# Language-model tower on eight cores: scales of the last quad in two halves, and new instruction orders on four engines

**Profiler page.** How to read it: one execution, slowest core, us unless ns; L and a number is a source line. 1 busy time by engine, 2 the same in 40 slices (tenths; PEclk the granted TensorE clock), 3 DMA queues, 4 the chain that set the end, 5 groups by cost and what they waited for, 6 DMA issues and landing times.

```text
span 140.0 us, 2047 instructions; the slowest of 8 cores (136.2 to 140.0 us)
## 1 busy us (share of the span) xinstructions
PE 105.3 (75%) x600; PEld 70.3 (50%) x600; DVE 116.7 (83%) x333; ACT 102.8 (73%) x159; POOL 53.4 (38%) x58
## 2 busy tenths in 40 slices
PE   5930049014989760799999999999999999999900
PEld 5800048014756140233446466756687767868900
DVE  5819677959989968947689994989999899999973
ACT  3080368999999999964987977799899896778000
POOL 5778888840000400000060606118372207549150
PEclk9999999955599985556999999999999999999995
DMA  1878999760000000000015690075209864279435
GB/s 9 115 184 216 270 207 172 108 78 2 0 0 5 2 0 0 0 0 0 0 37 112 129 161 14 0 150 108 52 2 169 169 117 150 44 106 147 157 114 186
DMA packets 9075, 12.22 MB, mean 87 GB/s; under 512 B 932, under 2 KB 7464, under 8 KB 9064
## 3 DMA queue, kind: packets, MB, share of 16 engines
q0 software_dynamic: 4704, 7.34, 31.3%
q1 hardware_dynamic: 4360, 4.75, 12.5%
HBM read 4.75 MB, written 2.10 MB: 49 GB/s over the span
## 4 chain that ended last, share of the span: by engine, by line
PE 58%; ACT 19%; issue 7%; DMA 6%; DVE 6%; POOL 1%; DVEq 1%; POOLq 0%; ACTq 0%
PE H L1083 22%; PE O L1115 10%; PE X L1068 5%; PE X L1115 5%; DMA E<-table,idx 5%; PE T L998 3%; ACT bt L448 3%; PE O L1129 3%; PE X L1129 3%; PE X L1052 2%; ACT xb L438 2%; ACT xnT L431 2%; PE X L1064 2%; ACT acc L566 1%; ACT u_lo L555 1%
## 5 line engine op out<-in xcount | busy, mean ns | idle before, releaser
L503 ACT ACTIVATE gf<-H,b_eff,gelu_scale 128x512 f32<-128x512 f32 x32 | 24.6, 776 | 9.3 <-PE H L1083 8.9
L1083 PE MATMUL H<-x_hi,t 128*128 128x512 f16 x64 | 26.0, 406 | 4.4 <-issue 4.4
L1083 PE MATMUL H<-x_lo,t 128*128 128x512 f16 x64 | 25.9, 405 | 0.0
L774 DVE SCALAR_TENSOR_TENSOR u_lo<-gf,g_s,u_hi 128x512 f16<-128x512 f32 x32 | 23.0, 746 | 0.0
L998 PE MATMUL T<-ident,xn 128*128 128x128 f32 x64 | 10.3, 314 | 16.3 <-DVE xn L655 14.2
L367 POOL TENSOR_SCALAR rs<-mv 128x4 f32<-128x4 f32 x4 | 2.1, 532 | 42.3 <-DVE mv L621 42.3
L998 PEld LDWEIGHTS T<-ident,xn 128*128 128x128 f32 x64 | 8.5, 162 | 18.7 <-DVE xn L655 15.0
L512 ACT ACTIVATE u_hi<-gf,g_s 128x512 f16<-128x512 f32 x25 | 17.1, 716 | 0.0
L360 POOL DMA_INDIRECT E<-table,idx x10 | 15.6, 1562 | 3.4 <-issue 3.4
L527 ACT ACTIVATE sq<-gf 128x1024 f32<-128x1024 f32 x16 | 16.4, 1051 | 0.2
L1115 PE MATMUL O<-t,u_lo 128*128 128x258 f16 x64 | 14.8, 272 | 0.0
(11 more groups left out here) (162 smaller groups left out, 253.5 us busy)
## 6 DMA issues: line engine op xcount, KB each, us to landing
sq<-sq POOLq DMA_DIRECT2D x6, 512.0 KB, 4.8
E<-end_bias_b POOLq DMA_DIRECT2D x4, 512.0 KB, 5.6
out<-E SPq DMA_DIRECT2D x3, 512.0 KB, 3.7
sq<-w_t SPq DMA_DIRECT2D x2, 512.0 KB
acc<-w_t SPq DMA_DIRECT2D x4, 256.0 KB
mat<-mats SPq DMA_DIRECT2D x1, 384.0 KB, 6.9
E<-table,idx POOLq DMA_INDIRECT x16, 6.0
out<-E SPq DMA_DIRECT2D x1, 256.0 KB, 2.2
```

Of the source, the lines that this page charges most:

```text
L503: nc.scalar.activation(gf[:, m, :], H[m % 2][:, :], ACT.Gelu, scale=gelu_scale[:, :], bias=b1_eff[:, m:m + 1]).then_inc(gelu_done, 1)
L774: nc.vector.scalar_tensor_tensor(u_lo[:, g % 2, m, :], gf[:, m, :], g2_s[:, m:m + 1], u_hi[:, g % 2, m, :], ALU.mult, ALU.subtract).then_i ...
L1083: last = nc.tensor.matmul(H[m % 2][:, :], t1[:, k, m * P:(m + 1) * P], x[:, g % 2, k, :], start=(k == 0 and x is x_hi), stop=(k == KD - 1 ...
```

**Old kernel.**

- time, median of 3 runs: 141.58 us (141.49 to 144.15)
- the profiled execution: 141.69 us, span of the slowest core (core 2) 140.0 us
- spans of the eight cores: 136.2 to 140.0 us
- granted TensorE clock, means of the cores: 0.853 to 0.941
- busy: TensorE, VectorE, ScalarE, GpSimd: 75%, 83%, 73%, 38%
- ScalarE from 22 to 60 us: 36.66 us busy of 38
- TensorE from 60 to 120 us: 59.73 us busy of 60
- chain that ended last: TensorE 58%, ScalarE 19%, issue 7%, DMA 6%, VectorE 6%

**Computes.**

```python
# x: (8, 2048) tokens; D = 256, N = 64, hidden 1024
h = table[x] + tok_bias                              # gather of rows of 256 f32
n = layernorm(h)
Delta = softplus(n @ Wd.T + bd); dA = exp(A * Delta); B_t = n @ WB.T + bB
dB = (dA - 1) / (A + EPS) * B_t
Ct = exclusive cumprod of dA along the sequence
s = cumsum(dB / (Ct + EPS))                          # along the sequence
h = h + (Ct * Ct * s) @ Wo.T + bo
f = layer_norm(layernorm(h), ln1_g, ln1_b)
u = gelu(f @ ternary(w1).T + b1)                     # 256 -> 1024
h = h + layer_norm(u, ln2_g, ln2_b) @ ternary(w2).T + b2
```

**Modification.**

`hidden_scales` takes a first tile and a number of tiles. Quads 0 to 2 still do four tiles in one call; quad 3 does two calls of two tiles, and each `finish` waits for its own tile's scale rather than for the quad's. Beside that, the lists of all four engines are laid in another order: the gathers, the small constants at the start, the places of weight rounding and bias work, the split of the high parts between ScalarE (25 to 23) and VectorE (7 to 9), and the interleaving of first and second products. The lists hold the same calls otherwise.

```diff
@@ GpSimd
-            def hidden_scales(g):
+            def hidden_scales(g, first, tiles):
-                pool.wait_ge(var_done, g + 1)
-                nc.gpsimd.tensor_scalar(s_low[:, g, :], s_var[:, g, :], 0.0, US * US * LN_EPS * HID * HID, ALU.max,
-                                        ALU.add).then_inc(low_done, 1)
+                c, end = slice(first, first + tiles), g * QT + first + tiles
+                if first == 0:
+                    pool.wait_ge(var_done, g + 1)
+                    nc.gpsimd.tensor_scalar(s_low[:, g, :], s_var[:, g, :], 0.0, US * US * LN_EPS * HID * HID, ALU.max,
+                                            ALU.add).then_inc(low_done, 1)
                 pool.wait_ge(low_done, g + 1)
-                nc.gpsimd.tensor_tensor(s_rs[:, g, :], s_low[:, g, :], half[:, :], ALU.pow).then_inc(pow_done, 1)
-                pool.wait_ge(pow_done, g + 1)
-                nc.gpsimd.tensor_scalar(s_alpha[:, g, :], s_rs[:, g, :], wscale[:, 1:2], float(HID), ALU.mult,
-                                        ALU.mult).then_inc(alpha_done, 1)
+                nc.gpsimd.tensor_tensor(s_rs[:, g, c], s_low[:, g, c], half[:, 0:tiles],
+                                        ALU.pow).then_inc(pow_done, tiles)
+                pool.wait_ge(pow_done, end)
+                nc.gpsimd.tensor_scalar(s_alpha[:, g, c], s_rs[:, g, c], wscale[:, 1:2], float(HID), ALU.mult,
+                                        ALU.mult).then_inc(alpha_done, tiles)
-            gather(0); gather(1); gather(3); gather(2); gather(7); gather(4); gather(5); gather(6); gather(8)
-            gather(9); gather(10); gather(11); gather(13); gather(14); gather(12); gather(15)
+            gather(0); gather(1); gather(3); gather(2); gather(5); gather(4); gather(6); gather(9); gather(12)
+            gather(7); gather(10); gather(11); gather(8); gather(15); gather(13); gather(14); inverse_deviation2(0, 4)
...
-            add_end(2); square_mean(2); add_end(3); hidden_scales(2); square_mean(3); hidden_scales(3)
+            add_end(2); square_mean(2); hidden_scales(2, 0, 4); square_mean(3); hidden_scales(3, 0, 2)
+            hidden_scales(3, 2, 2)
@@ ScalarE
-            lay_bias(1); softplus_of_a(); lay_bias(2); lay_bias(3); rough_deviation1(0, 2); rough_deviation1(2, 2)
-            weight_sums(0); copy_xt(0); round_weights(0); rough_deviation1(4, 2); input_term(0); decay_input(0)
-            decay_input(1); softplus_part(0); rough_deviation1(6, 2); weight_sums(1); input_term(1)
-            rough_deviation1(8, 4); step_decay(0); decay(0); round_weights(1); copy_xt(1); square_decay(0)
-            normalise1(8, 4); decay_input(2); input_term(2); rough_deviation1(12, 2); rough_deviation1(14, 2)
...
-            decay_input(4); input_term(4); decay_input(5); softplus_part(2); input_term(5); decay(1); high_x(0)
-            square_decay(1); decay(2); square_decay(2); step_decay(2); gelu(0, 0); gelu(0, 1); high_hidden(0, 0)
+            softplus_of_a(); lay_bias(1); lay_bias(2); lay_bias(3); rough_deviation1(0, 2); rough_deviation1(2, 2)
+            weight_sums(0); copy_xt(0); round_weights(0); decay_input(0); input_term(0); rough_deviation1(4, 2)
+            rough_deviation1(6, 2); weight_sums(1); decay_input(1); softplus_part(0); round_weights(1); input_term(1)
+            copy_xt(1); rough_deviation1(8, 4); step_decay(0); decay(0); input_term(2); square_decay(0)
+            normalise1(8, 4); rough_deviation1(12, 2); decay_input(2); decay_input(3); rough_deviation1(14, 2)
+            input_term(3); copy_xt(2); softplus_part(1); whole_w2(); copy_xt(3); decay_input(4); step_decay(1)
+            input_term(4); decay_input(5); softplus_part(2); decay(1); step_decay(2); square_decay(1); high_x(0)
+            decay(2); input_term(5); square_decay(2); gelu(0, 0); gelu(0, 1); square(0, 0); gelu(0, 2); copy_sums()
...
@@ VectorE
             def finish(g, t):
-                dve.wait_ge(alpha_done, g + 1)
+                dve.wait_ge(alpha_done, g * QT + (t + 1))
...
-            attention_bias(); add_token_bias(0); column_parts(); attention_constants(); stats1(0, 2)
-            add_token_bias(2); aggregate1(0, 2); stats1(2, 2); inverse_deviation1(0, 2); normalise1(0, 2)
-            aggregate1(2, 2); inverse_deviation1(2, 2); normalise1(2, 2); gains(); weight_scale(0); add_token_bias(4)
+            column_parts(); attention_bias(); attention_constants(); add_token_bias(0); stats1(0, 2); aggregate1(0, 2)
+            add_token_bias(2); inverse_deviation1(0, 2); stats1(2, 2); aggregate1(2, 2); normalise1(0, 2)
+            inverse_deviation1(2, 2); gains(); normalise1(2, 2); weight_scale(0); add_token_bias(4); stats1(4, 2)
...
-            centre(3, 0); hidden_sum(3, 2); hidden_sum(3, 3); finish(2, 1); variance(3); finish(2, 2); finish(2, 3)
-            centre(3, 1); centre(3, 2); finish(3, 0); finish(3, 1); centre(3, 3); finish(3, 2); finish(3, 3)
+            finish(2, 1); finish(2, 2); variance(3); finish(2, 3); centre(3, 0); centre(3, 1); centre(3, 2)
+            finish(3, 0); finish(3, 1); centre(3, 3); finish(3, 2); finish(3, 3)
@@ TensorE
-            project(2); project(3); turn1(2); attention_out(0); attention_out(1); hidden_shift(); turn1(3); project(4)
-            project(5); turn2(0); output_sums(); first_product(0, 0); first_product(0, 1); attention_out(2)
-            first_product(0, 2); first_product(0, 3); attention_out(3); first_product(0, 4); first_product(0, 5)
-            attention_out(4); first_product(0, 6); first_product(0, 7); attention_out(5); turn2(1); attention_out(6)
+            project(2); project(3); hidden_shift(); turn1(2); attention_out(0); attention_out(1); project(4); turn1(3)
             project(5); turn2(0); output_sums(); first_product(0, 0); first_product(0, 1); attention_out(2)
+            attention_out(3); first_product(0, 2); first_product(0, 3); first_product(0, 4); first_product(0, 5)
+            output_rows(); first_product(0, 6); first_product(0, 7); attention_out(4); attention_out(5); turn2(1)
...
```

More of the change, by code:

```diff
@@ L53 @@
 NCOLS = COLS["gb"].stop
-HI_ACT = ((0, 0), (0, 1), (0, 3), (0, 6), (0, 4), (0, 7), (1, 2), (1, 0), (1, 1), (1, 4), (1, 5), (1, 7), (2, 1),
-          (2, 2), (2, 5), (2, 4), (2, 6), (2, 7), (3, 0), (3, 1), (3, 2), (3, 3), (3, 5), (3, 6), (3, 7))
-HI_DVE = ((0, 2), (0, 5), (1, 3), (1, 6), (2, 3), (2, 0), (3, 4))
+HI_ACT = ((0, 0), (0, 4), (0, 3), (0, 7), (0, 5), (1, 0), (1, 1), (1, 2), (1, 4), (1, 5), (2, 0), (1, 7), (2, 4),
+          (2, 5), (2, 7), (2, 6), (3, 1), (3, 2), (3, 4), (3, 3), (3, 5), (3, 6), (3, 7))
+HI_DVE = ((0, 1), (0, 2), (0, 6), (1, 3), (2, 1), (1, 6), (2, 2), (2, 3), (3, 0))
 class Unit:
@@ L403, in _ @@
-            gather(0); gather(1); gather(3); gather(2); gather(7); gather(4); gather(5); gather(6); gather(8)
-            gather(9); gather(10); gather(11); gather(13); gather(14); gather(12); gather(15)
-            inverse_deviation2(0, 4); inverse_deviation2(4, 4); add_squares(0, 0); add_squares(0, 1); add_end(0)
-            inverse_deviation2(8, 4); add_squares(1, 0); add_squares(1, 1); inverse_deviation2(12, 4); square_mean(0)
-            hidden_scales(0); add_end(1); add_squares(2, 0); add_squares(2, 1); square_mean(1); hidden_scales(1)
@@ new lines, in _ @@
+            gather(0); gather(1); gather(3); gather(2); gather(5); gather(4); gather(6); gather(9); gather(12)
+            gather(7); gather(10); gather(11); gather(8); gather(15); gather(13); gather(14); inverse_deviation2(0, 4)
+            inverse_deviation2(4, 4); add_squares(0, 0); add_squares(0, 1); add_end(1); inverse_deviation2(8, 4)
+            add_squares(1, 0); add_squares(1, 1); inverse_deviation2(12, 4); square_mean(0); hidden_scales(0, 0, 4)
+            add_end(0); add_squares(2, 0); add_squares(2, 1); square_mean(1); hidden_scales(1, 0, 4); add_end(3)
@@ L575, in _ @@
-            normalise1(8, 4); decay_input(2); input_term(2); rough_deviation1(12, 2); rough_deviation1(14, 2)
-            input_term(3); decay_input(3); copy_xt(2); softplus_part(1); whole_w2(); copy_xt(3); step_decay(1)
-            decay_input(4); input_term(4); decay_input(5); softplus_part(2); input_term(5); decay(1); high_x(0)
-            square_decay(1); decay(2); square_decay(2); step_decay(2); gelu(0, 0); gelu(0, 1); high_hidden(0, 0)
-            gelu(0, 2); high_hidden(0, 1); gelu(0, 3); square(0, 0); square(0, 2); gelu(0, 4); gelu(0, 5)
@@ new lines, in _ @@
+            input_term(4); decay_input(5); softplus_part(2); decay(1); step_decay(2); square_decay(1); high_x(0)
+            decay(2); input_term(5); square_decay(2); gelu(0, 0); gelu(0, 1); square(0, 0); gelu(0, 2); copy_sums()
+            gelu(0, 3); high_hidden(0, 0); gelu(0, 4); gelu(0, 5); high_hidden(0, 4); square(0, 2); square(0, 4)
+            gelu(0, 6); gelu(0, 7); high_x(1); square(0, 6); high_hidden(0, 3); gelu(1, 0); high_hidden(0, 7)
```

(87 more changed lines are left out.)

**Estimate beforehand.** Three limits in a row: gathers and first normalisation until about 20 us, ScalarE from 22 to 60 us, TensorE and its clock from about 57 to 133 us. 141.6 - 0.7 - 1.0 - 0.3 = 139.6 us, range 136.8 to 142.6.

**Outcome.** Change in run time: +4.3%.

The changed kernel takes 148.21 us (median; 147.0 to 148.43), the kernel before 142.68 us in the same comparison: 1.043 times as long, with an interval of 1.033 to 1.052. The forecast was 139.6 us.

The account below looks back on a forecast made before the run.

Parts of the forecast that it names:

- From 22 to 60 us ScalarE is the limit: Middle of the kernel: ScalarE is busy 36.66 of 38 us, so a new order only moves work about unless it starts earlier.
- The clock: Around the first product: core spans of 140.0 and 136.2 us allow 3.8 us at most; 1.0 us gain counted, gap ahead staying.
- The start: Up to the first transposes: constants moved into VectorE's idle time bring them 1.4 us earlier; half given back, 0.7 us gained.
- The earlier use of the second weight matrix: ScalarE takes this matrix earlier, its last transfer issued only at about 19 us; half of the 1.4 us is given back.
- The tail: Last four finishing steps: with two tiles at a time the first two start earlier, the last two wait; 0.3 us gained.
- The strongest way to the other side: Other TensorE gaps keep the clock at 0.50 for 5 us more on the slowest core: 144 us; slower had chance 0.11.

**Why the prediction was wrong.**

The main cause: the new orders space TensorE's work so that it runs for longer at the granted clock 0.50 (1.2 GHz) in two stretches, in which the other engines wait for TensorE. The change takes 148.2 us where the kernel before takes 142.7 us. The first stretch goes from the third turn (the eight transposes of the third quad) to the first product of the second stage: 20.6 to 22.3 us on the eight cores, before 17.7 to 19.6 us. The second goes from there to TensorE's last group of matmuls: 76.8 to 77.1 us on seven cores, before 75.2 to 75.5 us on three cores and 72.8 to 72.9 us on five.

With 62 transposes of a constant put into TensorE's gaps, and every order of the change kept, the two stretches took 17.7 to 19.3 us and 71.4 to 71.7 us, and the kernel took 140.1 us beside 143.3 us of the kernel before. So added work that only keeps TensorE busy took the whole loss away. What it gained beyond that is not to the credit of the new orders: the kernel before also loses the clock ahead of the first product, and what such transposes would give it was not measured.

The steps of the forecast of 139.6 us, one by one:

- *From 22 to 60 us ScalarE is the limit, so a new order only moves work about.* This step failed. It read ScalarE's busy 36.66 of 38 us as the limit that would stay. In the changed kernel it is busy for 30.85 us of them on the slowest core: TensorE works there from 40.6 to 55.8 us with 0.33 us of idle time, at 0.50 for most of it, and ScalarE idles 3.74 us for the fourth turn, whose result it copies. On cores that keep 1.00 the new order, with transposes added, takes 17.7 to 17.9 us from the third turn to the first product, and the kernel before 17.7 us at best, so the new order is hardly worse in itself.
- *The clock: 1.0 us to be gained.* This term had the wrong sign, and it is the one that decided. Only the low clock behind the first product was looked at, and it was taken that the gap ahead of it would stay and the rest improve. That gap is 6.5 to 6.8 us in the changed kernel and was 3.7 to 5.6 us before. With 12 transposes added it is 3.7 to 4.2 us on the three cores that keep 1.00 through the stretch ahead of it, so it grows with the low clock and not with the order. What rows of before showed for the stage ahead was passed over: there TensorE ran the second turn, two projections and the third turn with 0.25 us between them, and the clock came up to 1.00 in that time. The new order starts the second turn 3.1 us earlier, the projections 2.0 us earlier and the third turn not at all, since TensorE waits for ScalarE twice (1.42 us for a copy, 1.47 us for a normalisation). The same work is thinned out, and the clock is at 0.50 when the attention products come, which take 2.07 us and not 1.13 us. Behind the first product seven cores are at the low clock for 11 to 12 us, where before three cores were for about 8 us and five for some 3 us.
- *The start: 0.7 us to be gained.* It was nil in the median of the cores, where the first transposes begin at 18.78 us, before at 18.73 us; on the slowest core of each kernel it was 0.6 us (18.77 and 19.36 us). VectorE's two idle times, for the first gather and for ScalarE, did go, but other constants were now in front of the second normalisation from 16.44 to 17.93 us.
- *The earlier use of the second weight matrix costs 0.7 us.* Only the slowest core waited for its transfer, 1.07 us.
- *The tail: 0.3 us to be gained.* This held, with the scales of the last quad made for two tiles at a time: from the variance to the end of the last finishing step 4.11 us on the slowest core, before 4.38 us.
- *The strongest way to the other side: gaps on TensorE keep the clock low for 5 us more, half of that is lost, 144 us.* The mechanism was right and its size too small. It counted one such time; there were two stretches. On the slowest core the first cost 3.6 us and the second 1.4 us.

Which change of order costs what: with the lists of before up to the first product and the new ones behind it the kernel took 144.1 us beside 142.3 us of the kernel before, so some 3.7 of the 5.5 us lost come from the early lists. With the new lists and only the fourth attention product put back, two first products further behind the third as before, it took 145.9 us. The six cores caught by the low clock behind the first product then had it for about 8 us and not for 11 to 12 us, and took 75.1 to 75.4 us for the second stretch and not 76.8 to 77.1 us. Cores that come back to the high clock soon take the same with the late lists old and new, 72.8 and 72.7 us.

Which single call of ScalarE opens the early gaps was not tried by itself. The rows show where they come from. First ScalarE of the kernel before, core 6, then of the changed kernel, core 4: the rounding of the second weight matrix ("acc"), the copy that TensorE's projections wait for ("xnT") and the normalisation that its third turn waits for ("xn").

```profile
31.71 2.08 ACT L566 ACTIVATE acc<-acc,magic_col,winv 128x2048 f32<-128x2048 f32 x1
33.81 1.10 ACT L431 COPY xnT<-T 128x512 f32<-128x512 f32 x2
...
35.13 2.06 ACT L425 ACTIVATE xn<-E,nb,rs 128x256 f32<-128x256 f32 x4
```

```profile
29.16 2.08 ACT L570 ACTIVATE acc<-acc,magic_col,winv 128x2048 f32<-128x2048 f32 x1
31.26 0.56 ACT L452 ACTIVATE bt<-X,bb_s,a_inv 64x256 f32<-64x256 f32 x1
31.85 1.07 ACT L435 COPY xnT<-T 128x512 f32<-128x512 f32 x2
...
36.08 2.06 ACT L429 ACTIVATE xn<-E,nb,rs 128x256 f32<-128x256 f32 x4
```

In both lists the copy stands behind the rounding. The rounding comes 2.6 us earlier, one more call stands between it and the copy, and so the copy comes only 2.0 us earlier, where the turn that it copies comes 3.1 us earlier. The calls `rough_deviation1(8, 4)`, `step_decay(0)` and `decay(0)`, which before ran ahead of the rounding, now stand between the copy and the normalisation, which comes 1.0 us later than before.

The Trainium skill's page "TensorE: Matmul & The Clock Gate" says (section "What's actually happening") that "the default state is throttled, and activity releases the throttle". These traces agree: transposes put in the gaps, whose result nothing reads, brought the attention products from 2.07 to 1.13 us.

**What to carry to other kernels.**

Before moving work of other engines ahead, look at what it does to the spacing of TensorE's work: the same matmuls started 3 us earlier but with two gaps of 1.4 us between them made the following ones take nearly twice as long (2.07 us and not 1.13 us). In a trace, an instruction that takes 1.97 us in one place and 1.04 us in another is the quickest sign of the clock, and the stretch between two fixed events on the eight cores of one kernel, where the order is the same (72.7 us on one core of the changed kernel, 77.0 us on another), shows what the clock alone costs, without a run. Where a gap can't be closed, transposes of a constant into a free bank may be worth more than they cost: 62 of them brought this kernel from 148.2 to 140.1 us.

**What the runs showed of the hardware.**

- With 44 transposes added, two cores with the same program, which reached the third turn at 37.20 and 37.32 us, ran from 40 to 50 us at 1.00 and at 0.57; the first had stood 1.50 us ahead of that turn, the second 2.55 us. Their spans were 134.5 and 139.7 us. With 12 transposes two cores that came there at 37.78 and 37.77 us, after 1.54 and 2.12 us, took 17.94 and 20.64 us to the first product. So the time of the slowest of eight cores depends on which cores lose the clock.
- TensorE can be busy without a break and stay at 0.50: on core 3 of the changed kernel all windows of 2 us from 64 to 74 us have it busy for 2.00 us at that clock. Seven cores had the low clock for 11 to 12 us behind the first product, and no core had it for longer than about 8 us when one of the two attention products in a row was put back to its old place.
- Transposes hold the clock, and bring it back. With 62 of them added, 36 in a row (4.15 us) handed over to a first product at 1.00. On another core the clock was 0.50 when the 36 began and 1.00 when they ended; there they took 5.14 us. The Trainium skill's page "TensorE: Matmul & The Clock Gate" says (section "Part 4: PE-mode transpose") that full rate doesn't engage in transpose mode. Here the measurement differs: eight transposes of 128x128 f32 took 1.97 us at 0.50 and 1.04 us at 1.00.
